# A recommendation tower on eight cores: loads laid out in multiples of 16 partitions, chunk operands in compact tensors, a second load queue, and W1 awaited bank by bank

## The chip, the cores and the metric

One Trainium2 chip, 8 cores. Each core runs the same program on 128 of the 1024 batch rows (BT = 128) and holds all weights; there is no traffic between cores. The metric is the device time in microseconds of the slowest core, as the median of several runs.

## What is computed

For each batch row, 39 embedding rows of 16 floats are looked up (24 fields have tables of 1000 or 1250 rows, 15 have larger ones). Three layers of a compressed interaction network follow, each a sum over all pairs of an original field j and a field k of the layer before, and then a small MLP:

```
e = stack([tbl_f[ids[:, f]] for f in range(39)], axis=1)      # [B, 39, 16]
def cin(X0, Xi, W, b):                                        # W: [128, 39 * Fi]
    return einsum('hjk,bjd,bkd->bhd', W.reshape(H, 39, Fi), X0, Xi) + b[None, :, None]
x1 = cin(e, e, W0, b0);  x2 = cin(e, x1, W1, b1);  x3 = cin(e, x2, W2, b2)
z  = concat([x1.sum(2), x2.sum(2), x3.sum(2)], 1)             # [B, 384]
h  = relu(concat([z, dense], 1) @ W_top1 + b_top1)
y  = relu(h @ W_top2 + b_top2) @ W_top3                       # [B, 1]
```

## The kernel before, in words

A core's columns are (batch row, d) pairs: 128 x 16 = 2048, in 16 groups g of 128 columns, and these in five chunks q (2, 4, 4, 4 and 2 groups; a chunk of 4 groups is 512 columns wide). The order of all work is written out by hand, one instruction stream for each engine, with semaphores between them.

**Lookup.** PE spreads the block indices of four fields over a PSUM bank (`spread_blocks`, L779), DVE (even n) and ACT (odd n, two operations, L481 and L484) turn a bank into one-hot rows, PE multiplies them with the table (`look_up`, L798), DVE picks the row within the block and adds up (`pick_rows`, L623, and `keep_rows`, L632, which counts `small_kept`). Tables of 1000 rows lie on 125 partitions (tables_a, in two loads of 8 and 9 fields), those of 1250 rows on 79 (tables_b). The 15 large tables are gathered by POOL (L412) straight into `emb`. ACT copies 20 fields behind the 39 (`wrapped`, L498), so that field j + delta is found for every delta.

**Weights.** W0 comes as two halves, w0a and w0b, that are added (`w0_folded`, L419 on POOL). W0 and W1 are each split into a rounded part `hi` (ACT, L496 and L500) and a rest `lo` (DVE, L650, for banks 0 to 3 of W1; POOL, L423, for banks 4 to 9; POOL, L425, for W0). W1 has ten banks of 512 columns.

**x0.** PE transposes `emb` (L815) into four banks; ACT copies banks 0 to 2 and DVE bank 3 to SBUF (L503, L658). Chunk 0's products are formed on the chip. For the others SP writes x0 to HBM (`x0_rows`, 59 rows, L389) and reads it back: `l0_left` repeats the 39 rows three times, `l0_right` has for each of three partition groups and seven t the rows shifted by delta = 3t + group (`load_l0`, L378 and L383).

**Layer 0** of a chunk is seven products l0_left x l0_right (`multiply`, L680 on DVE; of chunk 1 three on POOL, L437), a split of each into hi and lo (L530, L688) and three matmuls with W0 (`layer0`, L857). It gives x1 of the chunk (L518, L694).

**Layer 1** of a group g is ten banks of three matmuls with W1 (`layer1`, L882 to L886) into a ring of six PSUM banks. ACT scales half of the banks by x0 (L540), DVE multiplies and adds up the others (L724 to L729), POOL adds ACT's (L455 to L469). `Plan` objects say after which bank of which group each step of the next chunk's layer 0 is put in (`SECOND` for chunk 1, `LATER` for the others). EARLY = 2 products of chunk 1 stand before layer 1. A tail with W2 and the MLP ends the program; its weights are loaded late.

All loads except the gathers are issued by SP, in program order: ids, consts, eye, tables_a, tables_b (L363), W1 in two halves (L366), w0a and w0b, bias, b1.

Of the kernel before, what the change touches and what calls it, by code (L numbers as in the profile page):

```python
# [134 lines left out]
EARLY = 2  # L135
SECOND = Plan({(0, 1): (2,), (0, 3): (3,)},
# [31 lines left out]
WARM = (8, 24, 4, 2)  # L168


def build(nc, a, y_out):
# [8 lines left out]
    x0_rows = nc.dram_tensor("x0_rows", [ROWS, COLS], fp32)  # L180

    ctx = ExitStack()
    with ctx:
# [45 lines left out]
        l0_right = l0_right_all[0:P0, :].rearrange("p (t n) -> p t n", t=NT0)  # L229
# [793 lines left out]
```

## Time and profile before

| | |
|---|---|
| median of 3 runs | 264.0 us (263.28 to 265.88) |
| profiled execution, span of the slowest core (core 5) | 262.3 us; all cores 258.0 to 262.3 |
| PE busy | 197.6 us (75%) |
| DVE busy | 163.2 us (62%) |
| POOL busy | 159.2 us (61%) |
| ACT busy | 125.3 us (48%) |
| chain that ended last | DMA 31%, PE 24%, SP's queue 20%, DVE 19% |
| moved by DMA | 16.58 MB, mean 63 GB/s |

The span runs from the first to the last instruction of a core in one profiled execution; the measured time is that of other executions without a profile and has a little around it. Busy shares are means over the whole span, which has a part with hardly any computing (up to about 95 us) and a part in which PE, DVE and POOL are all nearly full. A wait is named by the engine and line that waited and by what ended the wait.

### The profile page before, as it was taken

To read this page: it belongs to the slowest core of one execution; us is meant where nothing else is said; L and a number is where in the kernel's file an instruction comes from. 1 tells how busy PE (TensorE), PEld (TensorE's weight loads), DVE (VectorE), ACT (ScalarE), POOL (GpSimd) and SP (SyncE) were. 2 spreads that over 40 slices of the span, in tenths; PEclk is the share of its full clock that TensorE was granted. 3 is DMA by queue.
4 is the path that set the end of the run, shared out by engine and by line. 5 is a ranking of instruction groups with operands and counts; after the bars stand their busy time and mean duration, and the time that the engine had idled before them with its cause. 6 is when DMAs were issued, how large, how long until landed. Compare 5 with 4: busy or idle time off the path is not lost.

```text
span 262.3 us, 3194 instructions; the slowest of 8 cores (258.0 to 262.3 us)
## 1 busy us (share of the span) xinstructions
PE 197.6 (75%) x936; PEld 160.9 (61%) x936; DVE 163.2 (62%) x442; ACT 125.3 (48%) x387; POOL 159.2 (61%) x151
## 2 busy tenths in 40 slices
PE   6270001994991019993899999989999999999996
PEld 6270001894870017781676888858888768887895
DVE  2165000688310069962999979999697999988201
ACT  2132000473030058480886578965577763778102
POOL 5771000069400019998599989999999998798100
PEclk9686555598598558999599999999999999999999
DMA  2431039500055511643002641005449500000000
GB/s 34 106 66 25 23 103 290 162 7 6 34 117 92 88 52 42 86 82 82 12 0 47 94 85 53 0 2 47 67 89 310 214 1 2 1 0 0 2 0 1
DMA packets 9206, 16.58 MB, mean 63 GB/s; under 512 B 1246, under 2 KB 5373, under 8 KB 8805
## 3 DMA queue, kind: packets, MB, share of 16 engines
q1 hardware_dynamic: 8709, 16.26, 26.8%
q0 software_dynamic: 480, 0.12, 0.8%
q8 instruction: 7, 0.11, 0.2%
q14 instruction: 10, 0.08, 0.1%
HBM read 15.96 MB, written 0.42 MB: 62 GB/s over the span
## 4 chain that ended last, share of the span: by engine, by line
DMA 31%; PE 24%; SPq 20%; DVE 19%; issue 3%; POOL 2%; ACT 0%; DVEq 0%; POOLq 0%
DMA l_right<-x_rows 22%; SPq L366 9%; DVE acc L729 8%; DMA b_rows<-in_b 6%; DVE products L680 5%; PE y_ps L882 5%; SPq L383 5%; PE y_ps L883 5%; PE y_ps L886 5%; PE y_ps L939 3%; DMA x_rows<-x_place 3%; SPq L363 2%; SPq L361 2%; DVE w_lo L650 2%; DVE products_lo L688 2%
## 5 line engine op out<-in xcount | busy, mean ns | idle before, releaser
L540 ACT ACTIVATE scaled<-y_ps,x_t 128x128 f32<-128x128 f32 x296 | 84.9, 377 | 35.2 <-PE y_ps L886 34.9
L729 DVE SCALAR_TENSOR_TENSOR acc<-y_ps,x_t,acc 128x128 f32<-128x128 f32 x296 | 83.0, 339 | 6.7 <-PE y_ps L886 6.3
L455 POOL TENSOR_TENSOR scaled<-scaled 128x512 f32<-128x512 f32 x58 | 80.6, 1389 | 10.6 <-ACT scaled L540 5.3
L882 PE MATMUL y_ps<-w_hi,x_hi 128*128 128x512 f32 (+1 forms) x160 | 68.1, 425 | 6.0 <-DVE acc L729 5.9
L883 PE MATMUL y_ps<-w_lo,x_hi 128*128 128x512 f32 (+1 forms) x160 | 63.5, 397 | 0.0
L886 PE MATMUL y_ps<-w_hi,x_lo 128*128 128x512 f32 (+1 forms) x160 | 63.2, 395 | 0.0
L882 PEld LDWEIGHTS y_ps<-w_hi,x_hi 128*128 128x128 f32 x160 | 30.9, 193 | 15.1 <-DVE acc L729 8.2
L680 DVE TENSOR_TENSOR products<-l_left,l_right 117x512 f32<-117x512 f32 (+1 forms) x25 | 22.0, 882 | 27.8 <-DMA l_right<-x_rows 27.8
L883 PEld LDWEIGHTS y_ps<-w_lo,x_hi 128*128 128x128 f32 x160 | 31.1, 194 | 6.7 <-issue 0.2
L886 PEld LDWEIGHTS y_ps<-w_hi,x_lo 128*128 128x128 f32 x160 | 30.8, 192 | 6.8
L530 ACT ACTIVATE products_hi<-products 117x512 fp32r<-117x512 f32 (+1 forms) x28 | 16.5, 594 | 27.4 <-DVE products L680 27.2
L857 PE MATMUL x_ps<-products_hi,w_hi 117*128 117x512 f32 (+1 forms) x28 | 11.4, 409 | 19.6 <-DVE products_lo L688 19.4
L688 DVE TENSOR_TENSOR products_lo<-products,products_hi 117x512 fp32r<-117x512 f32 (+1 forms) x28 | 23.3, 834 | 0.0
L419 POOL TENSOR_TENSOR w_sb<-products 117x896 f32<-117x896 f32 x1 | 2.1, 2080 | 33.6 <-DMA products<-in_w0b 33.6
L437 POOL TENSOR_TENSOR products<-l_left,l_right 117x512 f32<-117x512 f32 x3 | 4.7, 1584 | 29.3 <-DMA l_right<-x_rows 29.3
L798 PE MATMUL g_ps<-w_sb,scaled 79*128 79x256 f32 x4 | 2.0, 664 | 25.2 <-DMA w_sb<-in_tables_b 25.2
L857 PEld LDWEIGHTS x_ps<-products_hi,w_hi 117*128 117x128 f32 x28 | 5.4, 192 | 24.1 <-issue 19.1
L496 ACT ACTIVATE w_hi<-g_sb 128x512 fp32r<-128x512 f32 (+1 forms) x10 | 5.3, 605 | 28.3 <-DMA g_sb<-in_w 28.3
L412 POOL DMA_INDIRECT l_right<-in_tbl,ids_sb x15 | 14.5, 963 | 6.2 <-issue 3.8
L798 PEld LDWEIGHTS g_ps<-w_sb,scaled 79*128 79x128 f32 x4 | 1.2, 323 | 25.5 <-issue 25.4
L623 DVE TENSOR_TENSOR products<-g_ps,pick_b 128x512 f32<-128x512 f32 x1 | 0.7, 691 | 24.1 <-PE g_ps L798 24.1
L798 PE MATMUL y_ps<-w_sb,scaled 125*128 125x128 f32 (+1 forms) x42 | 10.5, 414 | 5.8 <-DMA w_sb<-in_tables_a 5.8
(113 smaller groups left out, 283.1 us busy)
## 6 DMA issues: line engine op xcount, KB each, us to landing
l_right<-x_rows SPq DMA_DIRECT2D x6, 546.0 KB
w_sb<-in_w SPq DMA_DIRECT2D x1, 2496.0 KB, 13.5
g_sb<-in_w SPq DMA_DIRECT2D x1, 1280.0 KB, 34.5
g_sb<-in_w SPq DMA_DIRECT2D x1, 1216.0 KB, 16.0
l_right<-x_rows SPq DMA_DIRECT2D x6, 156.0 KB
l_right<-x_rows SPq DMA_DIRECT2D x3, 273.0 KB
x_place<-in_wt SPq DMA_DIRECT2D x1, 768.0 KB, 18.5
l_left<-x_rows SPq DMA_DIRECT2D x3, 234.0 KB
```

Source lines behind the costliest of these rows:

```text
L366: sp.dma_start(w1_sb[:, cols], a["w1"][:, cols]).then_inc(w1_loaded[k], 16)
L412: pool.indirect_dma_start(out=emb[:, n, :], out_offset=None, in_=a[f"tbl_{ORDER[n]}"], in_offset=bass.IndirectOffsetOnAxis(ap=ids_sb[:, n: ...
L455: nc.gpsimd.tensor_tensor(total, total, scaled[:, k, n, :], ALU.add).then_inc(pool_step, 1)
L530: nc.scalar.activation(products_hi[:, part % HRING, 0:WIDTH[q]], products[:, t, 0:WIDTH[q]], ACT.Copy).then_inc(products_hi_made, 1)
L540: end = nc.scalar.activation(scaled[:, g % 2, i, m * H:(m + 1) * H], y_ps[:, (NBANK * g + n) % YRING, m * H:(m + 1) * H], ACT.Copy, scale= ...
L680: nc.vector.tensor_tensor(out, left, right, ALU.mult).then_inc(products_made, 1)
L688: nc.vector.tensor_tensor(products_lo[:, part % HRING, 0:WIDTH[q]], products[:, t, 0:WIDTH[q]], products_hi[:, part % HRING, 0:WIDTH[q]].b ...
L729: nc.vector.scalar_tensor_tensor(into, y, x, into, ALU.mult, ALU.add).then_inc(stepped, 1)
L857: mm(out, w0_hi[:, t, :], hi, start=t == 0, stop=False)
L882: mm(out, hi, w1_hi[:, cols], start=True, stop=False)
L883: mm(out, hi, w1_lo[:, cols], start=False, stop=False)
L886: mm(out, lo, w1_hi[:, cols], start=False, stop=True).then_inc(y_made, 1)
```

## The change

- **Partitions.** tables_a goes from 125 to 128 partitions, tables_b from 79 to 80, w0a and w0b from 117 to 128, x0 from 59 to 60 rows; the added rows are padding. The tables come from the host in the order of the partitions, so each partition reads one run.
- **Chunk operands.** Instead of one `x0_rows` tensor of 2048 columns there is a tensor for each chunk, as wide as the chunk. Delta becomes t + 7 x group, so that a partition's seven right-hand rows follow each other in HBM, and in SBUF `l0_right` is packed to the chunk's width. l0_left is loaded by three DMAs. Chunk 1's load has two parts (t below 3, the rest) in place of three.
- **Second queue.** consts, eye, bias and b1 are issued by ACT, ahead of its first work. SP issues ids, tables, w0a, w0b, and then W1 in four parts (2, 2, 3 and 3 banks).
- **W0** is folded by DVE after the lookups, not by POOL. **W1:** DVE makes `lo` of six banks (0 to 5), all ahead of its copies of x0; POOL of four. ACT rounds four banks, then wraps `emb`, then rounds the others. PE waits for each bank of W1 where group 0 first uses it, and for W0's lo part at chunk 1's first matmul; before, it waited for all of it ahead of layer 1.
- **Order.** All six index spreads come ahead of the lookups (three before). DVE copies x0 banks 1 and 3, ACT 0 and 2. EARLY is gone; chunk 1's products are put into group 0 after banks 5, 7 and 9. The warm-up matmuls are 28 and 12 in place of 24 and 4.

```
-PB = -(-RB // VB)                 +PB = 16 * -(-RB // (16 * VB));  PA_PAD = 128
-SPREAD_AHEAD = 3                  +SPREAD_AHEAD = N_BC
-ROWS = F + ND * NT0 - 1           +ROWS = F + ND * NT0
-LOADS = {1: (0, 2, 4, NT0)}       +LOADS = {1: (0, 3, NT0)};  W1_PARTS = ((0, 2), (2, 4), (4, 7), (7, 10))
-NBANK_DVE = 4                     +NBANK_DVE = 6
-EARLY = 2
-SECOND = Plan({(0, 1): (2,), (0, 3): (3,)},
-              {(0, 0): (0, 1), (0, 2): (2,), (0, 4): (3, 4), (0, 6): (5, 6)},
-              {(0, 1): (0,), (0, 3): (1,), (0, 5): (2, 3), (0, 7): (4,), (0, 9): (5,), (1, 1): (6,)},
-              {(0, 6): (0,), (0, 8): (1,), (1, 0): (2,), (1, 1): (3,), (1, 2): (4,), (1, 3): (5,), (1, 5): (6,)},
-              (1, 4), (1, 5), (1, 7))
+SECOND = Plan({(0, 5): (0,), (0, 7): (1,), (0, 9): (2, 3)},
+              {(0, 6): (0,), (0, 8): (1,), (1, 0): (2, 3), (1, 2): (4,), (1, 3): (5,), (1, 5): (6,)},
+              {(0, 9): (0,), (1, 1): (1, 2), (1, 3): (3, 4), (1, 5): (5,), (1, 6): (6,)},
+              {(0, 9): (0,), (1, 1): (1,), (1, 2): (2,), (1, 4): (3,), (1, 5): (4,), (1, 6): (5,), (1, 8): (6,)},
+              (1, 8), (1, 9), (1, 9))
-WARM = (8, 24, 4, 2)              +WARM = (8, 28, 12, 2)
-x0_rows = nc.dram_tensor("x0_rows", [ROWS, COLS], fp32)
+x0_rows = [None] + [nc.dram_tensor(f"x0_rows{q}", [ROWS, WIDTH[q]], fp32) for q in range(1, Q)]
-l0_right = l0_right_all[0:P0, :].rearrange("p (t n) -> p t n", t=NT0)
+l0_right = [l0_right_all[0:P0, 0:NT0 * w].rearrange("p (t n) -> p t n", t=NT0) for w in WIDTH]
...
 # SP
-for k, cols in enumerate((slice(0, NBANK // 2 * N), slice(NBANK // 2 * N, F * H))):
-    sp.dma_start(w1_sb[:, cols], a["w1"][:, cols]).then_inc(w1_loaded[k], 16)
 sp.dma_start(w0a_sb, a["w0a"]).then_inc(w0_loaded, 16)
 sp.dma_start(w0b_sb, a["w0b"]).then_inc(w0_loaded, 16)
+for k, (n0, n1) in enumerate(W1_PARTS):
+    cols = slice(n0 * N, min(n1 * N, F * H))
+    sp.dma_start(w1_sb[:, cols], a["w1"][:, cols]).then_inc(w1_loaded[k], 16)
...
-sp.dma_start(left, bass.AP(x0_rows, at, [[0, ND], [COLS, F], [1, w]])).then_inc(l0_loaded[q][0], 16)
+for delta in range(ND):
+    sp.dma_start(l0_left[F * delta:F * (delta + 1), q % 2, 0:w], x0_rows[q][0:F, :]).then_inc(l0_loaded[q][0], 16)
...
-    sp.dma_start(right[F * delta:F * (delta + 1), t0:t1, :],
-                 bass.AP(x0_rows, (delta + ND * t0) * COLS + at, [[COLS, F], [ND * COLS, t1 - t0], [1, w]])
+    sp.dma_start(l0_right[q][F * delta:F * (delta + 1), t0:t1, :],
+                 bass.AP(x0_rows[q], (NT0 * delta + t0) * w, [[w, F], [w, t1 - t0], [1, w]])
...
 # DVE
+dve.wait_ge(w0_loaded, 32)
+nc.vector.tensor_tensor(w0_sb[:, :, :], w0a_sb[0:P0], w0b_sb[0:P0], ALU.add).then_inc(w0_folded, 1)
-split_w1(range(3))
-for y in (3,):
+split_w1(range(NBANK_DVE))
+for y in (1, 3):
...
 # ACT
+for k, (n0, n1) in enumerate(W1_PARTS):
+    act.wait_ge(w1_loaded[k], 16)
+    for n in range(n0, n1):
+        ...
+    if k == 1:
+        act.wait_ge(small_kept, 1 + [f1 >= ROWS - F for _, f1, _, _ in GROUPS].index(True))
+        nc.scalar.activation(emb[:, F:ROWS, :], emb[:, 0:ROWS - F, :], ACT.Copy).then_inc(wrapped, 1)
...
 # PE, in layer1(g, n)
+if g == 0 and n < NBANK_DVE:
+    pe.wait_ge(w1_lo_made, n + 1)
+if g == 0 and n >= NBANK_DVE:
+    pe.wait_ge(w1_lo_rest_made, n - NBANK_DVE + 1)
```

## Rows read from the trace of the kernel before

**Rows 1.** Waits over the whole span: engine, line, tile, releaser: us in total, times, longest.

```profile
POOL w_sb L419 <- DMA products<-in_w0b: 33.6, 1, 33.6
...
ACT w_hi L496 <- DMA g_sb<-in_w: 28.3, 2, 27.1
DVE products L680 <- DMA l_right<-x_rows: 27.8, 3, 19.0
...
PE g_ps L798 <- DMA w_sb<-in_tables_b: 25.2, 1, 25.2
```

**Rows 2.** SP queue in order of time: start us, us, line, transfer, count.

```profile
13.70 23.25 SPq L366 DMA_DIRECT2D g_sb<-in_w  x2
...
102.38 1.34 SPq L383 DMA_DIRECT2D l_right<-x_rows  x3
```

**Rows 3.** Stretches: busy us (and instructions) of each engine, granted PE clock, DMA share, GB/s.

```profile
22.00:36.00 14.00, 0.00 (x0) 0.00 (x0) 1.07 (x2) 0.00 (x0) 0.00 (x0) 0.50 0.07 23
38.00:46.00 8.00, 0.95 (x2) 0.84 (x3) 0.00 (x0) 0.00 (x0) 0.00 (x0) 0.50 1.00 289
64.00:68.00 4.00, 4.00 (x17) 3.67 (x17) 2.83 (x7) 0.38 (x1) 4.00 (x3) 0.50 0.07 23
104.00:120.00 16.00, 16.00 (x69) 12.44 (x67) 11.50 (x36) 9.98 (x34) 14.75 (x14) 1.00 0.53 86
178.00:182.00 4.00, 4.00 (x19) 3.24 (x18) 4.00 (x12) 2.54 (x9) 3.77 (x4) 1.00 0.44 46
```

**Rows 4.** The chain that ended last, the store of x0: start us, us.

```profile
61.64 7.40 DMA x_rows<-x_place
```

**Rows 5.** DVE in order of time, from 95 us on; idle before in brackets.

```profile
95.07 0.34 DVE L724 SCALAR_TENSOR_TENSOR acc<-y_ps,x_t,b_rows 128x128 f32<-128x128 f32 x1
...
114.62 0.35 DVE L724 SCALAR_TENSOR_TENSOR acc<-y_ps,x_t,b_rows 128x128 f32<-128x128 f32 x1
...
123.08 1.65 DVE L680 TENSOR_TENSOR products<-l_left,l_right 117x512 f32<-117x512 f32 x1 [7.34 <-DMA l_right<-x_rows]
...
198.51 0.42 DVE L680 TENSOR_TENSOR products<-l_left,l_right 117x256 f32<-117x256 f32 x1 [1.49 <-DMA l_right<-x_rows]
```

**Rows 6.** ACT in order of time, the first one-hot pair.

```profile
7.02 0.72 ACT L484 ACTIVATE scaled<-scaled,consts 125x512 f32<-125x512 f32 x1
```

**Rows 7.** PE in order of time, up to layer 1.

```profile
11.75 2.05 PE L798 MATMUL y_ps<-w_sb,scaled 125*128 125x128 f32 x8 [4.42 <-DMA w_sb<-in_tables_a]
...
57.30 1.91 PE L815 MATMUL y_ps<-eye,l_right 128*59 128x128 f32 x16
...
74.47 0.50 PE L882 MATMUL y_ps<-w_hi,x_hi 128*128 128x512 f32 x1
```

**Rows 8.** Groups by line in the first 60 us: busy us, mean ns, idle before.

```profile
L632 DVE TENSOR_REDUCE l_right<-products 128x64 f32<-128x512 f32 (+3 forms) x9 | 7.9, 892 | 0.0
...
L496 ACT ACTIVATE w_hi<-g_sb 128x512 fp32r<-128x512 f32 (+1 forms) x10 | 5.3, 605 | 28.3 <-DMA g_sb<-in_w 28.3
...
L623 DVE TENSOR_TENSOR products<-y_ps,pick_a 128x512 f32<-128x512 f32 x4 | 2.8, 692 | 7.5 <-PE y_ps L798 7.5
```

**Rows 9.** DVE in order of time, 55 to 64 us.

```profile
55.09 5.59 DVE L650 TENSOR_TENSOR w_lo<-g_sb,w_hi 128x512 fp32r<-128x512 f32 x3
60.61 1.00 DVE L658 COPY x_place<-y_ps 59x512 f32<-59x512 f32 x1
...
63.24 0.68 DVE L650 TENSOR_TENSOR w_lo<-g_sb,w_hi 128x512 fp32r<-128x512 f32 x1
```

**Rows 10.** POOL in order of time.

```profile
20.12 0.94 POOL L412 DMA_INDIRECT l_right<-in_tbl,ids_sb  x1 [0.27 <-issue]
...
56.74 9.27 POOL L423 TENSOR_TENSOR w_lo<-g_sb,w_hi 128x512 fp32r<-128x512 f32 x6
65.98 2.09 POOL L425 TENSOR_TENSOR w_lo<-w_sb,w_hi 117x896 fp32r<-117x896 f32 x1
...
97.62 4.67 POOL L437 TENSOR_TENSOR products<-l_left,l_right 117x512 f32<-117x512 f32 x3 [29.29 <-DMA l_right<-x_rows]
```

More of the change, by code:

```diff
@@ L290, in build @@
         w0_loaded = sem("w0_loaded")
-        w1_loaded = [sem(f"w1_loaded{k}") for k in range(2)]
+        w1_loaded = [sem(f"w1_loaded{k}") for k in range(len(W1_PARTS))]
         bias_loaded = sem("bias_loaded")
@@ L307, in build @@
         x0_kept = sem("x0_kept")
-        x0_stored = [sem(f"x0_stored{k}") for k in range(2)]
+        x0_stored = [None] + [sem(f"x0_stored{q}") for q in range(1, Q)]
         x0_t_made = sem("x0_t_made")
@@ L472, in _ @@
         def _(act):
+            act.dma_start(consts[:, :], a["consts"]).then_inc(consts_loaded, 16)
+            act.dma_start(eye[:, :], a["eye"]).then_inc(eye_loaded, 16)
+            act.dma_start(bias[:, 0:3 + C1 + C2], a["bias"]).then_inc(bias_loaded, 16)
+            act.dma_start(b1_rows[:, :], bass.AP(a["b1"].tensor, 0, [[0, 128], [1, H]])).then_inc(bias_loaded, 16)
             act.wait_ge(warm_made, 1)
@@ L488, in _ @@
                                  ACT.Copy).then_inc(spread_made, 1)
[L489 to L498 removed]
+            nc.scalar.activation(spread[:, 1:, :].rearrange("k t (i j) -> k t i j", j=F),
+                                 bass.AP(eye, 0, [[128, ROWS], [1, NT0], [NT0, ND], [1, F]]), ACT.Copy).then_inc(spread_made, 1)
+            for k, (n0, n1) in enumerate(W1_PARTS):
+                act.wait_ge(w1_loaded[k], 16)
+                for n in range(n0, n1):
+                    cols = slice(n * N, min(n * N + N, F * H))
+                    nc.scalar.activation(w1_hi[:, cols], w1_sb[:, cols], ACT.Copy).then_inc(w1_hi_made, 1)
+                if k == 1:
+                    act.wait_ge(small_kept, 1 + [f1 >= ROWS - F for _, f1, _, _ in GROUPS].index(True))
+                    nc.scalar.activation(emb[:, F:ROWS, :], emb[:, 0:ROWS - F, :], ACT.Copy).then_inc(wrapped, 1)
             act.wait_ge(w0_folded, 1)
             nc.scalar.activation(w0_hi[:, :, :], w0_sb[:, :, :], ACT.Copy).then_inc(w0_hi_made, 1)
[L501 removed]
+            for y in (0, 2):
                 act.wait_ge(x0_turned, y + 1)
@@ L678, in multiply @@
                 else:
-                    out, left, right = products[:, t, 0:w], l0_left[:, q % 2, 0:w], l0_right[:, t, 0:w]
+                    out, left, right = products[:, t, 0:w], l0_left[:, q % 2, 0:w], l0_right[q][:, t, :]
                 nc.vector.tensor_tensor(out, left, right, ALU.mult).then_inc(products_made, 1)
@@ L705, in _ @@
             sum_x1(0)
-            for t in range(EARLY):
-                multiply(1, t)
             dve.wait_ge(x0_t_kept, 2)
@@ L850, in layer0 @@
                 part = NT0 * (q - 1) + t
+                if part == 0:
+                    pe.wait_ge(w0_lo_made, 1)
                 if t == 0:
@@ L986 @@
                              np.arange(128)[:, None] // D == np.arange(SB)], axis=1).astype(np.float32)
-    tables_b = [np.asarray(inputs[f"tbl_{f}"]) for f in FIELDS_B]
+    tables_a = np.stack([np.asarray(inputs[f"tbl_{f}"]).reshape(PA, VA * D) for f in FIELDS_A], axis=1)
+    tables_b = np.stack([np.asarray(inputs[f"tbl_{f}"]) for f in FIELDS_B], axis=0)
+    tables_b = np.concatenate([tables_b, tables_b[:, :PB * VB - RB]], axis=1).reshape(NB, PB, VB * D).transpose(1, 0, 2)
     arrays = {
@@ L990 @@
         "eye": np.eye(128, dtype=np.float32),
-        "tables_a": np.concatenate([np.asarray(inputs[f"tbl_{f}"]) for f in FIELDS_A]),
-        "tables_b": np.concatenate(tables_b + [tables_b[0][:PAD_B]]),
-        "w0a": w0a.reshape(P0, NT0, H),
-        "w0b": w0b.reshape(P0, NT0, H),
+        "tables_a": np.concatenate([tables_a, tables_a[:PA_PAD - PA]]),
+        "tables_b": tables_b,
+        "w0a": np.concatenate([w0a.reshape(P0, NT0, H), np.zeros((128 - P0, NT0, H), W0.dtype)]),
+        "w0b": np.concatenate([w0b.reshape(P0, NT0, H), np.zeros((128 - P0, NT0, H), W0.dtype)]),
         "w1": W1.transpose(2, 1, 0).reshape(H, F * H),
```

75 lines of the change are left out of this document (26 added, 49 removed).

## The prediction

> **What bounds the kernel now.** I read the waits first. Four of them are 25 to 34 us long in total, and each ends on a transfer: the fold of W0 on POOL, the rounding of W1 on ACT, the lookups in the 1250-row tables on PE, the chunk products on DVE [rows 1]. Up to 123 us no engine is the bound; what is late is a load. The SP queue shows why the first three are late: SP stands 23.25 us in the issue of the two W1 halves, from 13.7 to 37 us [rows 2], and all that is behind them waits too. The windows say what moved in that time: from 22 to 36 us share 0.07 and 23 GB/s, so one engine of 16 was carrying tables_b, which has 79 partitions. As soon as W1 (128 partitions) is in flight the share is 1.00 at 289 GB/s. The store of x0 (59 rows) is again one engine: 64 to 68 us, 0.07 and 23 GB/s [rows 3], and its first part takes 7.4 us from issue to landing [rows 4].
>
> The Trainium skill (DMA: Bandwidth & Descriptors, section "Why a DMA increments its semaphore by 16 and not by 1") has the number of engines as the largest up to 16 that divides the slowest dimension of both sides: 1 for 79 and 59, 16 for 128 and 80, 15 for 60. The trace agrees for 79 and 59 with its 0.07; for 80 and 60 no run here shows it yet.
>
> Later, DVE stands 19.0 us in `multiply(1, 0)` [rows 1], 7.34 in `multiply(2, 0)` and 1.49 in `multiply(4, 0)` [rows 5], until the chunk's operands have come at 86 GB/s and share 0.53 (46 GB/s where the packets are 1 KB) [rows 3]. The first is the worst: the EARLY products stand in DVE's queue ahead of layer 1, so DVE reads no bank and PE stops when its six banks are full.
>
> **Part 1, up to x0.** After the change tables, W0 and W1 are 512 + 576 + 560 + 896 + 2496 KB, 5.16 MB (from the shapes), with 128 or 80 partitions. At 289 GB/s [rows 3] they take 17.9 us; begun at 3 us, the tables have come by 9, W0 by 12, W1 by 21. The bound on the other side is tables_b on one engine as now, 25 us; I take the W1 row, as 80 is a multiple of 16 like 128. The four small loads on ACT's queue cost ACT some 2 us before its first work, which a wait for the first spread bank hides.
>
> Next late is the lookup chain. All six index spreads now come first. ACT's first pair of operations ends at 7.74 us [rows 6]; with a spread and another pair (taken as 1.85) the one for n = 3 ends at 9.6, and the last spread lets PE begin lookups at 10. The first group takes 2.05 [rows 7], so DVE picks from 12 on. Seven picks of 512 columns at 0.69 and two short ones are 5.6 us, the nine reductions 7.9 [rows 8]: 13.5 us, to 25.5.
>
> Then on DVE, in order: the W0 fold, the bias scaling, six splits of W1, and only then copies y = 1 and 3 of x0. Here the change puts new work in front of x0. A split of 512 columns takes 0.68 us at 63.24, but three took 5.59 together beside POOL's [rows 9]. The fold has 896 columns: 0.68 x 896/512 = 1.2 alone, 2.1 by POOL's operation of that size [rows 10]; I take 1.3, since POOL has hardly begun. With the bias, 26.9. POOL's four splits wait for bank 6 of W1 to be rounded: ACT rounds banks 0 to 3, waits for the seventh `small_kept` (about 23.8), wraps, and rounds at 0.54 each (10 in 5.3 [rows 8]), so POOL starts at 26, splits for 6.1 (six take 9.27) and makes w0_lo in 2.1 [rows 10], to 34. Until 34 DVE's splits take about 1.7 each, 4.2 of them; the other 1.8 take 0.6 each: 35.1. Two copies at 0.95 (1.00 [rows 9], overlapped): x0 is kept at 37.0 us, now at 61.6 [rows 4]. Bounds: no split slowed, 32.4; every one slowed and PE's lookups slow too, 41. I stand near the middle because the rows beside POOL are the nearest.
>
> The Trainium skill (SBUF — State Buffer, section "Who interferes with whom") says that a VectorE instruction with two SBUF inputs and a GpSimd one that reads SBUF shut each other out for a whole instruction. By that rule no split on DVE is free of it while POOL splits, which speaks against this move; the trace agrees with 5.59 us for three against 0.68 for one.
>
> Covers: PE's transposes begin when the picks and 28 warm-up matmuls are through, about 26.5, and take 1.9 [rows 7]; 12 more warm-ups end at 31, before x0 is kept. POOL's last gather is issued at 20.1 us as now [rows 10]; it would have to land after 33 to matter. ACT's own two copies end by 29. PE's clock is 0.50 in the first-chunk matmuls now [rows 3], after a gap on PE; the gap stays, so I take nothing off them.
>
> **Part 2, x0 to layer 1.** Now 61.6 to 74.47, 12.9 us [rows 4, 7]. The same chain stays, less 0.8, as the low part of x0 (a DVE operation with two SBUF inputs) no longer runs beside POOL's splits: layer 1 at 49.1. The waits for W1 and W0, now bank by bank, find all of it done by 36 and cost nothing; uncovered, each would hold PE, and behind it ACT and DVE, for one split of 1.7.
>
> **Part 3, layer 1 to g = 2.** DVE starts g = 2 at 114.62, 40.1 us after PE's first layer 1 [rows 5, 7]. Of that DVE works from 95.07 on: 19.5 us [rows 5]. After: 1.5 until bank 1 is there, the same 19.5, two products more that were done before it (2.5; between 0.7 and 1.7 each), 0.7 for first banks that PE paces: 24.2, so g = 2 at 73.3. This needs the first part of the chunk load by layer 1 + 5 = 54, the second by 59.
>
> Cover: the loads. The store of 60 rows, 120 KB: 7.4 if one engine as now [rows 4]; on all engines 7.4 less 5.2 (120 KB at 23 GB/s) plus 0.4, 2.6, which I take (5 us more would still find the first part in time). SP issues six DMAs, so bytes flow from about 40.8. At what rate? Low end 86 GB/s, high end 289 [rows 3]. Runs grow from 2 KB to 6, 8 and 14 KB, and rows stand 2 KB apart in place of 8 KB. 86 GB/s at 2 KB and 46 at 1 KB are 42 and 45 packets a us, with the engines half idle: the time goes per packet, or per row of 8 KB of which a part is read. Both shrink. At three partitions each the 39 rows of a DMA fill 13 engines; 13/16 of the W1 rate is 235 GB/s, which I take. Then 1.92 MB land by 49, in time. POOL's three products (4.67 [rows 10]) end at 54; `multiply(1, 3)` at about 60.7 frees the buffer, the second chunk's 1.68 MB take 7.1 + 2 and land at 70, and `multiply(2, 0)` is due at 74.4. Down to 147 GB/s that holds.
>
> **Part 4, the rest.** From 114.62 to 262.3 is 147.7 us; less the stalls of 7.34 and 1.49 [rows 5], 138.9. The LATER plan is the same, and POOL begins layer 1 some 5 us behind DVE, where it is 7 behind now (102.3 against 95.07 [rows 5, 10]), so it doesn't become the bound.
>
> **Sum.** Span 73.3 + 138.9 = 212.2 us. The profiled span is 262.3 and the median 264.0, so 1.7 us lie around it: 213.9, say **214 us**, 50 less. x0 earlier 24.6, part 2 0.8, part 3 15.9, stalls 8.8.
>
> **Rival A, chunk loads stay at 86 GB/s.** Either the runs aren't merged (a view of 39 x 7 x 512 with overlapping rows), or it was not the size of packets that held them. Price: 1.92 MB land at 40.8 + 22.4 = 63.2; POOL's products end at 67.9; from there g = 2 is 12.3 us away (102.3 to 114.62 now [rows 5, 10]): 80.2, 6.9 late. The next load takes 20.7 as now (102.38 to 123.08 [rows 2, 5]), to 88.6, 7.3 late; the last chunk's 1.5 stay. 15.7 more: **230 us**. Chance 0.17, as no row shows reads of this tensor at another pitch or run.
>
> The Trainium skill (DMA: Bandwidth & Descriptors, section "Specifications") puts the smallest transfer for line rate at 512 B; by it 2 KB packets have nothing to gain from becoming 14 KB, which gives rival A's time. The trace has 86 GB/s at 2 KB, far under the 289 of W1, so it doesn't agree that 2 KB suffices.
>
> **Rival B, the front comes out otherwise.** With no collision on DVE x0 is kept at 32.4 and part 3 may be 2 us shorter: **207** or less, chance 0.07. With all of it slow x0 is at 41 and part 3 three longer: **221** or more, chance 0.06.
>
> **Rival C, slower than before.** The compact tensors put a chunk's 60 rows into 120 KB, and 13 engines read overlapping runs of it at once; if they queue at the same few places of HBM, the rate r (GB/s) falls. The losses are 1917/r - 15.5 us at chunk 1, 1677/r - 11.4 at chunk 2 and 1677/r - 18.9 at chunk 3 (its window now is 20.9 us): 5271/r - 45.8. They reach the 50 us of the gain at r = 55. At the lowest rate of such reads, 46 GB/s [rows 3], the loss is 69 us and the time **283 us**. Against it: with the same overlap it is 86 now, and fewer packets ask less. Chance 0.02.
>
> **Chances and range.** Forecast 0.68 (207 to 221), A 0.17, B 0.13, C 0.02. Range 205 to 231: it takes in A and all but the edges of B. About 1% is what a measurement of this kernel can tell from no change. Faster by more: 0.97; within: 0.01; slower: 0.02.
>
> **What would show it.** Right: share near 1 from 3 to 21 us, with SP's issues short; the x0 stores begin near 37; splits of 1.7 us on DVE; layer 1 at 49; no wait of DVE on a chunk load over 1 us, and these loads over 150 GB/s; g = 2 near 73; 139 us from there to the end. Wrong: `multiply(1, 3)`, POOL's first product or `multiply(2, 0)` waiting for DMA (A); x0 far from 37 (B); or the 139 us growing, since PE, DVE and POOL, no longer held up by stalls, meet one another more; that would put the time above 221.

## The result and the profile after

The changed kernel takes **239.05 us** (238.36 to 240.14, 6 runs) against 264.24 for the kernel before (263.28 to 265.88, 6 runs): ratio 0.905, 95% interval 0.900 to 0.911, a gain of 25 us where 50 were forecast (214 us, range 205 to 231). Some executions, of the kernel before too, show a lower granted clock on two or four cores of one half and take 7 to 13 us longer, and are counted apart below. The profiled execution spans 236.6 us on its slowest core, core 2; cores 0 to 3 span 235.3 to 236.6 us and cores 4 to 7 225.8 to 229.1, where before the eight lay between 258.0 and 262.3, with neither half behind.

The page of the kernel after, transfers in 40 slices of 5.9 us (first row: busy share of the DMA engines in tenths, 9 is 90% or more):

```profile
DMA  5998000038804720000482000499000000000000
GB/s 101 234 341 243 7 0 0 0 83 179 162 19 90 175 60 0 3 1 0 92 178 36 3 0 0 118 319 359 10 1 0 1 3 0 1 0 3 1 0 0
DMA packets 4811, 16.70 MB, mean 71 GB/s; under 512 B 1484, under 2 KB 2174, under 8 KB 4315
```

The loads do what was forecast: the tables, W0 and W1 are in after 4 of 40 slices (24 us), and no stretch at share 0.07 is left of [rows 3]. The stores of x0, now of 60 rows (120 KB each), land 2.1 us after their issue on core 2, where the first one took 7.4 [rows 4]. SP's queue on core 2 (start, us) has nothing of the 23.25 us of [rows 2]:

```profile
4.95 3.46 SPq L368 DMA_DIRECT2D g_sb<-in_w  x4
...
49.82 1.70 SPq L387 DMA_DIRECT2D x_rows<-x_place  x4
```

The chunk loads run at 196 GB/s where [rows 3] had 86. Stretch 46 to 55 us of core 5 (busy us and instructions of PE, PEld, DVE, ACT, POOL; PE clock, DMA share, GB/s):

```profile
46.00:55.00 9.00, 9.00 (x40) 7.13 (x41) 1.81 (x7) 2.38 (x7) 0.00 (x0) 0.72 0.82 196
```

A mean share of 0.82 is what 13 busy engines of 16 give (0.81), though single windows of 2 us reach 0.90 on this core. The Trainium skill (DMA: Bandwidth & Descriptors, section "Why a DMA increments its semaphore by 16 and not by 1") takes the largest number up to 16 that divides the slowest dimension, 13 for 39 rows; the trace's mean share agrees. On core 2 the rate is lower, 156 to 186 GB/s from 52 to 62 us. DVE waits for no chunk load any more, and POOL's first product still does, for 17.2 to 18.6 us. So the stalls of [rows 1] and [rows 5] on transfers are all gone, yet half of the forecast is missing. DVE in order of time on core 2 shows two new losses, one in the front ("remote" is a releaser that the profile can't name; no core signals another here):

```profile
24.56 1.29 DVE L622 TENSOR_TENSOR products<-y_ps,pick_a 128x512 f32<-128x512 f32 x2 [9.21 <-remote]
...
37.42 1.08 DVE L652 TENSOR_TENSOR w_sb<-products 117x896 f32<-117x896 f32 x1
...
38.54 9.48 DVE L649 TENSOR_TENSOR w_lo<-g_sb,w_hi 128x512 fp32r<-128x512 f32 x6
...
47.95 1.85 DVE L659 COPY x_place<-y_ps 60x512 f32<-60x512 f32 x2
```

and one between layer 1 and g = 2, where DVE waits for PE at every second bank (core 2):

```profile
72.99 1.75 DVE L688 TENSOR_TENSOR products_lo<-products,products_hi 117x512 fp32r<-117x512 f32 x1
79.09 0.35 DVE L722 SCALAR_TENSOR_TENSOR acc<-y_ps,x_t,b_rows 128x128 f32<-128x128 f32 x1 [4.36 <-PE y_ps L890]
...
85.35 1.13 DVE L727 SCALAR_TENSOR_TENSOR acc<-y_ps,x_t,acc 128x128 f32<-128x128 f32 x4 [3.64 <-PE y_ps L890]
...
92.31 1.13 DVE L727 SCALAR_TENSOR_TENSOR acc<-y_ps,x_t,acc 128x128 f32<-128x128 f32 x4 [1.76 <-PE y_ps L890]
...
98.43 0.35 DVE L722 SCALAR_TENSOR_TENSOR acc<-y_ps,x_t,b_rows 128x128 f32<-128x128 f32 x1 [0.70 <-PE y_ps L890]
```

Core 5 has the second loss but not the first. Its picks begin ten microseconds earlier:

```profile
14.65 0.69 DVE L622 TENSOR_TENSOR products<-y_ps,pick_a 128x512 f32<-128x512 f32 x1 [2.86 <-PE y_ps L796]
...
28.66 1.08 DVE L652 TENSOR_TENSOR w_sb<-products 117x896 f32<-117x896 f32 x1
29.78 9.48 DVE L649 TENSOR_TENSOR w_lo<-g_sb,w_hi 128x512 fp32r<-128x512 f32 x6
```

And the kernel before had the same lateness. Its second pick on core 3, and on core 5:

```profile
24.93 0.69 DVE L623 TENSOR_TENSOR products<-y_ps,pick_a 128x512 f32<-128x512 f32 x1 [10.88 <-remote]
```

```profile
15.76 0.69 DVE L623 TENSOR_TENSOR products<-y_ps,pick_a 128x512 f32<-128x512 f32 x1 [1.23 <-PE y_ps L798]
```

There it cost nothing, since every core then waited for tables_b until 45 us. The change took this cover away.

The times at which PE's semaphore counts in the trace say what was late. In the changed kernel PE's first lookup ends at 16.42 us on core 2 and its signal stands at 24.54; on core 5 the two are 14.61 and 14.62. For cores 0 to 3 this delay is 7.0 to 10.7 us, for cores 4 to 7 it is 0.01 to 0.02.

### The profile page after: what moved, and what is told of

It is laid out like the page before. It is cut to its first block, busy times and chain, and to the rows that moved or that the text cites. A ratio compares the mean times of both kernels' runs of the same rounds, so it can differ in the third digit from the quotient of the medians.

```text
span 236.6 us, 3256 instructions; the slowest of 8 cores (225.8 to 236.6 us)
## 1 busy us (share of the span) xinstructions
PE 201.8 (85%) x960; PEld 163.9 (69%) x960; DVE 168.1 (71%) x446; ACT 123.5 (52%) x386; POOL 156.3 (66%) x148
## 3 DMA queue, kind: packets, MB, share of 16 engines
q1 hardware_dynamic: 3738, 16.23, 26.4%
## 4 chain that ended last, share of the span: by engine, by line
PE 34%; POOL 30%; DVE 21%; issue 5%; another core or an unknown queue 4%; DMA 3%; ACT 2%; POOLq 0%; ACTq 0%; DVEq 0%
POOL scaled L449 20%; PE y_ps L890 5%; PE y_ps L886 5%; PE y_ps L887 5%; DVE acc L727 5%; DVE w_lo L649 4%; PE y_ps L940 4%; DVE l_right L631 3%; DVE products_lo L688 3%; POOL scaled L453 3%; DMA eye<-in_eye 3%; POOL scaled L459 3%; DVE products L680 3%; PE x_ps L843 2%
## 5 line engine op out<-in xcount | busy, mean ns | idle before, releaser
L727 DVE SCALAR_TENSOR_TENSOR acc<-y_ps,x_t,acc 128x128 f32<-128x128 f32 x296 | 83.2, 339 | 14.8 <-PE y_ps L890 14.3
L886 PE MATMUL y_ps<-w_hi,x_hi 128*128 128x512 f32 (+1 forms) x160 | 66.9, 418 | 0.3 <-ACT x_hi L516 0.3
L688 DVE TENSOR_TENSOR products_lo<-products,products_hi 117x512 fp32r<-117x512 f32 (+1 forms) x28 | 24.2, 871 | 0.0
L857 PE MATMUL x_ps<-products_hi,w_hi 117*128 117x512 f32 (+1 forms) x28 | 12.1, 431 | 11.3 <-DVE products_lo L688 11.3
L680 DVE TENSOR_TENSOR products<-l_left,l_right 117x512 f32<-117x512 f32 (+1 forms) x25 | 21.4, 860 | 0.0
L409 POOL DMA_INDIRECT l_right<-in_tbl,ids_sb x15 | 14.4, 957 | 7.0 <-issue 4.3
L418 POOL TENSOR_TENSOR w_lo<-g_sb,w_hi 128x512 fp32r<-128x512 f32 (+1 forms) x4 | 6.6, 1689 | 15.9 <-ACT w_hi L493 15.9
L431 POOL TENSOR_TENSOR products<-l_left,l_right 117x512 f32<-117x512 f32 x3 | 4.6, 1573 | 18.6 <-DMA l_right<-x_rows 18.6
L453 POOL TENSOR_TENSOR scaled<-scaled 128x256 f32<-128x256 f32 x16 | 13.2, 827 | 1.3
L441 POOL TENSOR_TENSOR diag<-x_t,consts 128x312 f32<-128x312 f32 x15 | 13.2, 878 | 1.1 <-PE g_ps L901 1.1
L459 POOL TENSOR_TENSOR scaled<-scaled,acc 128x256 f32<-128x256 f32 x15 | 11.6, 776 | 1.4 <-DVE acc L727 0.3
L901 PE MATMUL g_ps<-diag,x 128*128 128x320 f32 x32 | 11.4, 439 | 1.0 <-POOL x L463 1.0
L763 PEld LDWEIGHTS y_ps<-eye 128*128 128x128 f32 x84 | 11.4, 219 | 0.3
```

What stands on the lines that cost most here:

```text
L453: nc.gpsimd.tensor_tensor(total[:, 0:2 * H], total[:, 0:2 * H], total[:, 2 * H:], ALU.add).then_inc(pool_step, 1)
L459: nc.gpsimd.tensor_tensor(total[:, 0:2 * H], total[:, 0:2 * H], acc[:, k, :, :].rearrange("c i h -> c (i h)"), ALU.add).then_inc(pool_step, 1)
L680: nc.vector.tensor_tensor(out, left, right, ALU.mult).then_inc(products_made, 1)
L688: nc.vector.tensor_tensor(products_lo[:, part % HRING, 0:WIDTH[q]], products[:, t, 0:WIDTH[q]], products_hi[:, part % HRING, 0:WIDTH[q]].b ...
L727: nc.vector.scalar_tensor_tensor(into, y, x, into, ALU.mult, ALU.add).then_inc(stepped, 1)
L857: mm(out, w0_hi[:, t, :], hi, start=t == 0, stop=False)
```

## The experiments

The first four ran together on one chip (kernel before there: 264.0 us), the next four on a second (264.4), the last four on a third (264.1).

**e1: the old plan of layer 0.** `SECOND` is the plan that places chunk 1's layer 0 work in groups 0 and 1.

```
+EARLY = 2
-SECOND = Plan({(0, 5): (0,), ...
+SECOND = Plan({(0, 1): (2,), (0, 3): (3,)}, ...      (as before)
...
             sum_x1(0)
+            for t in range(EARLY):
+                multiply(1, t)
```

> The changed kernel with the order of chunk 1's layer 0 as it was before the change: EARLY = 2 products ahead of layer 1 and the old SECOND plan. Theory (lockstep): under the new plan PE's layer 0 matmuls of chunk 1 stand in PE's queue at the very bank at which DVE makes what they need, so PE and DVE wait for each other by turns through groups 0 and 1, 36.9 us from PE's first layer 1 to g = 2 on DVE where I forecast 24.2. The chunk's first load part has landed by then (no DVE wait for it in the changed kernel), so the old plan costs no wait and gives 24 to 27 us: 10 to 13 us less, about 227. Rival (the two groups are slow because DVE and POOL lock each other, or because POOL starts late, and not by the plan): 35 us or more stays, time 236 to 241. Rival 2 (the load isn't there in time): DVE waits over 3 us for a DMA in its first products, and the gain is under 8 us.

Two of six executions gave 227.74 and 228.58 us, 11 below the changed kernel; four, counted apart, gave 239.25 to 239.62, and in these the other two cores of the late half span 224.3 to 226.9 us, as they do in the first two. From layer 1 to g = 2 core 2 now takes 21.0 us and cores 3 and 5 take 21.4 (core 3: 62.0 to 83.3), where the changed kernel takes 36.9, 35.7 and 36.7. DVE on core 3, with 0.2 us of waits for PE left in it:

```profile
62.24 1.28 DVE L681 TENSOR_TENSOR products<-l_left,l_right 117x512 f32<-117x512 f32 x2
...
75.11 1.00 DVE L689 TENSOR_TENSOR products_lo<-products,products_hi 117x512 fp32r<-117x512 f32 x1
76.04 0.34 DVE L725 SCALAR_TENSOR_TENSOR acc<-y_ps,x_t,b_rows 128x128 f32<-128x128 f32 x1
...
83.32 0.35 DVE L725 SCALAR_TENSOR_TENSOR acc<-y_ps,x_t,b_rows 128x128 f32<-128x128 f32 x1
```

Of the 15.9 us on core 2, 4.6 come back: g = 2 to the end takes 142.7 us here and 138.1 in the changed kernel. The second loss is the new plan's. Its `split_lo` and `layer0` have product t at the same bank or one or two later: (0, 9) and (0, 9) for t = 0, (1, 1) and (1, 1) for t = 1. PE meets the matmul of t before DVE has made its low part, the banks behind it come late, and DVE waits for them. In the old plan four to six banks lie between. PE's waits for the low parts on core 2 in this stretch (us, times, longest), in the changed kernel and then in e1:

```profile
PE x_ps L857 <- DVE products_lo L688: 10.7, 5, 6.2
```

```profile
PE x_ps L860 <- DVE products_lo L689: 0.3, 1, 0.3
```

The longest one costs more than itself. PE stands from 68.6 to 74.9 us on core 2, and the clock it is then granted is 0.50 (1.2 GHz) where it had been 1.00. From 75 to 83 us it does a matmul every 0.43 us in place of 0.23. In e1 it doesn't stop for long and keeps 1.00 (core 2, the changed kernel and then e1):

```profile
74.88 0.77 PE L857 MATMUL x_ps<-products_hi,w_hi 117*128 117x512 f32 x1 [6.24 <-DVE products_lo L688]
...
75.00:83.00 8.00, 6.16 (x14) 4.39 (x15) 2.61 (x6) 2.17 (x6) 6.81 (x7) 0.50 0.85 183
```

```profile
75.00:82.00 7.00, 7.00 (x32) 5.79 (x32) 6.84 (x22) 4.75 (x16) 6.49 (x7) 1.00 0.74 163
```

What comes back is not due to an early g = 2: in e9 core 1 begins g = 2 at 77.7 us and takes 138.2 from there, in e1 core 1 begins it at 83.3 and takes 142.6. It goes with the old plan. In e1 POOL's products end at 69.7 us on core 2, and when DVE begins g = 2 (82.1) POOL has only begun to add up g = 1; from there PE and ACT wait for POOL's sums (PE 5.8 us, ACT 11.1). In the changed kernel POOL has ended g = 1 by g = 2. That this is the whole of the 4.6 us is argued from these rows and not tested.

**e2: W1 loaded after the lookups.** To see whether the busy DMA engines hold up the front.

```
+            sp.wait_ge(looked_up, len(GROUPS))
             for k, (n0, n1) in enumerate(W1_PARTS):
```

and ScalarE copies the wrapped rows before it awaits W1.

> The changed kernel with the four W1 loads issued only when PE has finished all lookups, and ACT's wrap of emb ahead of its rounding of W1. In the changed kernel cores 0 to 3 begin DVE's picks at 22 to 25 us, with PE's signals arriving in a burst, cores 4 to 7 at 14 to 16; the 16 DMA engines are full until about 24 us. Theory (full DMA engines hold up the signals between engines on that die): all eight cores begin picks at 14 to 17 us, the two dies end within 3 us of each other, the slowest core keeps x0 at 41 to 45 us instead of 50, and the time falls by 5 to 8 us to about 232, although W1 now lands only at 31 to 34 us. Rival (that die is slow for another reason, such as the second queue): the picks of cores 0 to 3 still begin past 20 us, and with W1 late as well the time is 239 to 246.

235.47 us (234.57 to 236.31). On core 1 the DMA engines are nearly idle from 14 to 24 us, share 0.06, and the picks are as late as ever:

```profile
14.00:24.00 10.00, 5.30 (x30) 5.05 (x29) 0.75 (x1) 2.39 (x4) 5.66 (x6) 1.00 0.06 9
```

```profile
25.19 1.29 DVE L622 TENSOR_TENSOR products<-y_ps,pick_a 128x512 f32<-128x512 f32 x2 [9.59 <-remote]
```

So it is not the traffic. The time falls by 3.6 us all the same, and DVE's splits show where: on core 1 they begin at 39.15 us, 3.2 ahead of POOL's, and the six take 3.69 us in place of 9.48.

**e3: x0 kept before the splits.**

```
-            split_w1(range(NBANK_DVE))
             for y in (1, 3):
...
             for t in range(NT0):
                 multiply(0, t)
+            split_w1(range(NBANK_DVE))
```

> The changed kernel with DVE's six splits of W1 moved from ahead of its two copies of x0 to behind the seven products of chunk 0. Theory (the splits stand on the path to x0): they take 9.5 us ahead of the copies beside POOL's splits; without them x0 is kept 8 to 9.5 us earlier, and behind the products they run alone at 0.68 us each, 4.1 us, in a gap of DVE of 5.8 us in which PE does chunk 0's matmuls. Layer 1 starts 7 to 9 us earlier, time 230 to 232. Rival (layer 1 then waits for W1's lo parts, or chunk 1's load comes too late for its place): layer 1 starts under 4 us earlier, or the gain is lost in waits of DVE or PE before g = 2; time 235 to 239.

229.23 us (228.93 to 230.14), ratio 0.870 (0.867 to 0.872), 9.8 us less. DVE's copies on core 3 wait only for PE's transposes, and the splits, after POOL's are through, cost little:

```profile
40.33 1.93 DVE L658 COPY x_place<-y_ps 60x512 f32<-60x512 f32 x2 [1.59 <-PE y_ps L813]
...
47.05 3.69 DVE L649 TENSOR_TENSOR w_lo<-g_sb,w_hi 128x512 fp32r<-128x512 f32 x6
```

**e4: one load queue.** The four small loads go back to SP's queue, `consts` and `eye` right behind `ids`, the others behind W1.

> The changed kernel with the second queue undone: consts and eye go out on SP right behind ids, bias and b1 behind W1. Theory A (full DMA engines hold the signals up): cores 0 to 3 still begin picks past 20 us. Theory B (the second queue does it): they begin at 14 to 17 us and the time falls by 6 to 9 us. Apart from that eye, which in the changed kernel lands at 6.6 to 8.5 us because it shares the engines with the tables, lands at about 4 to 5 us ahead of them, and one-hot rows begin 2 to 3 us earlier; bias and b1 land at about 24 us, before DVE needs them. So by A the time is 236 to 239, by B 229 to 233.

Five executions gave 237.67 to 239.89 us, the sixth, counted apart, 246.44: no change. On cores 0 to 3 the second pick is as late (24.0 to 25.4 us). On cores 4 to 7 picks begin at 12.0 to 12.5 us in place of 14.0 to 16.2, as `eye` is there at 4.9 us and not at 6.9 (core 5). These cores' last pick ends at 25.7 to 26.4 us in place of 28.0 to 30.0. The second queue costs the front 2 to 4 us where nothing else is late, and nothing on the cores that set the time.

**e5 and e6: what made the chunk loads slow.** Both keep the changed transfers, of 39 partitions each (the 112 and 37 in the expectation of e6 are slips), and change only the distance of x0's rows in DRAM: 64 bytes more than a row in e5, so that packets are 2 KB again, and 8 KB in e6, as before the change.

```
-    ... nc.dram_tensor(f"x0_rows{q}", [ROWS, WIDTH[q]], fp32) ...
+    ... nc.dram_tensor(f"x0_rows{q}", [ROWS, WIDTH[q] + 16], fp32) ...   (e5)
+    ... nc.dram_tensor(f"x0_rows{q}", [ROWS, 2048], fp32) ...            (e6)
```

> The changed kernel with the DRAM rows that hold x0 for a chunk set 64 bytes apart (a row of 14 KB is broken into seven pieces of 2 KB, with 64 bytes unused between them); nothing else changes. In the changed kernel the loads of the first chunk of layer 0 moved at 175 to 215 GB/s, before at 86. Theory A (the number and size of the packets made the difference: 2 KB before, 14 KB after): the loads fall back towards 86 GB/s, the second part of the first chunk lands some 15 us later, about 27 us after the stores, and VectorE or GpSimd wait for it before layer 0; time 239 to 250 us. Theory B (the distance between the rows made it: 8 KB before, 2 KB after): they stay at 175 GB/s or more, and the time stays at 239 us.

> The changed kernel with the rows of x0 set 8 KB apart in DRAM, as they were before; a packet is then 2 KB as before, and the partition layout (ranges of 112 rather than 37 partitions to a transfer) stays as changed. Theory A (packet size): as slow as the run with the rows 64 bytes further apart, near 86 GB/s. Theory B (distance): slow here, near 86 GB/s, and fast in that run. Theory C (neither; what made the loads slow was something else of the old layout, such as 13 transfers to a chunk or what ran beside them): fast in both, 175 GB/s or more, and the time stays at 239 us.

e5: 238.18 us (237.88 to 238.59). e6: 250.17 us (248.80 to 250.18). The load of chunk 1 on core 5, e5 and then e6:

```profile
46.00:55.00 9.00, 9.00 (x40) 7.09 (x39) 1.60 (x6) 2.37 (x7) 0.00 (x0) 0.71 0.80 201
```

```profile
50.00:64.00 14.00, 12.71 (x58) 9.89 (x56) 4.93 (x16) 5.82 (x20) 0.00 (x0) 0.86 0.63 89
```

Packets of 2 KB reach 201 GB/s from rows 2 KB apart and 89 from rows 8 KB apart; the two runs have the same 7502 packets. Theory B holds: the distance of the rows was it, the length of the runs nothing. Only these distances were run (2 KB, 2 KB and 64 bytes, 8 KB), so where between them the rate falls, and why, stays open. The Trainium skill (DMA: Bandwidth & Descriptors, section "Specifications") puts the smallest transfer for line rate at 512 B; with 2 KB as good as 14 KB the trace of e5 agrees, where the 86 GB/s of before seemed to speak against it.

**e7: gathers after the lookups.**

```
             pool.wait_ge(ids_loaded, 16)
+            pool.wait_ge(looked_up, len(GROUPS))
             for n in range(NS, F):
```

> The changed kernel with GpSimd's indirect gathers of the large tables issued only once TensorE has signalled its last lookup; nothing left out. On cores 0 to 3 VectorE's second pick began at 24 to 25 us in every run so far, on cores 4 to 7 at 14 to 16, and on cores 0 to 3 it began when the last gather was landing. Theory A (TensorE's signals on cores 0 to 3 are held up while gathers are under way): picks begin at 14 to 16 us on all eight cores and end at 27 to 29. Theory B (it is a fixed delay of cores 0 to 3, or has to do with the loads): they begin at 24 to 25 on cores 0 to 3 as before. The gathers themselves land later, about 22 us after the last lookup is signalled, so that x0 and with it the whole kernel comes later or at most as early: with A x0 at 48 to 52 us on all cores and 236 to 245 us in all, with B over 250 us.

238.67 us (238.43 to 239.12). Picks begin at 14.1 to 16.3 us on all eight cores and end at 28.3 to 30.4, and every signal of a lookup stands within 0.02 us of the lookup's end. Theory A holds: signals of PE come late on the one half of the chip while POOL's gathers are under way. All cores now span 231.0 to 236.6 us. The gain is lost again, as the last gather is issued at 42.6 (core 2), and x0 waits for that:

```profile
16.33 0.69 DVE L623 TENSOR_TENSOR products<-y_ps,pick_a 128x512 f32<-128x512 f32 x1 [2.85 <-PE y_ps L797]
...
31.45 3.75 DVE L650 TENSOR_TENSOR w_lo<-g_sb,w_hi 128x512 fp32r<-128x512 f32 x6
...
47.14 1.02 DVE L660 COPY x_place<-y_ps 60x512 f32<-60x512 f32 x1 [11.95 <-PE y_ps L814]
```

**e8: both findings together**, the edits of e1 and e3.

> The changed kernel with both findings taken together: VectorE keeps x0 before it splits its banks of W1, and the plan of layer 0 of the second chunk is the old one (two products ahead of group 0, old places). My theory: the first gave 9.8 us, the second 11.0 in the executions where all clocks were alike, they lie one behind the other on the path, so 239.1 - 20.8 = 218 us, 217 to 220; a pair of cores may fall to a lower clock as in the run of the old plan alone, which would give 228 to 230 in those executions. Rival: with x0 10 us earlier the split banks of W1 (or GpSimd's, which begin after them) come late for layer 1, and half of the gain is given back: 223 to 226.

**220.75 us** (219.78 to 221.72, 8 runs), 18.3 less than the changed kernel and 16% less than before. The late cores span 216.8 to 218.3 us, the others 207.8 to 211.9. Core 3 begins layer 1 at 50.5 and g = 2 at 75.4; the rest takes 142.8. The gain falls 2.5 short of 20.8. From layer 1 to g = 2 it takes 24.9 us where e1 took 21.4, and DVE now has a wait for the chunk load in it (core 3):

```profile
53.50 1.29 DVE L680 TENSOR_TENSOR products<-l_left,l_right 117x512 f32<-117x512 f32 x2 [1.74 <-DMA l_right<-x_rows]
```

**e9: POOL folds W0 again.**

```
+            pool.wait_ge(w0_loaded, 32)
+            nc.gpsimd.tensor_tensor(w0_sb[:, :, :], w0a_sb[0:P0], w0b_sb[0:P0], ALU.add).then_inc(w0_folded, 1)
             for n in range(NBANK_DVE, NBANK):
...
-            dve.wait_ge(w0_loaded, 32)
-            nc.vector.tensor_tensor(w0_sb[:, :, :], w0a_sb[0:P0], w0b_sb[0:P0], ALU.add).then_inc(w0_folded, 1)
```

> The changed kernel with one part undone: GpSimd folds W0, as before the change, behind its gathers; VectorE no longer does. In the changed kernel VectorE's fold took 1.08 us and stood between its last pick and its splits of W1, on the path. Theory: the path loses 1.1 us, 238.0 us (237.5 to 238.5). Rival: the port or the start of GpSimd's own splits makes VectorE's picks or splits longer by as much, 239.1 us; GpSimd itself has over 15 us of idle time there.

235.69 us, but from 232.42 to 238.56; in the profiled execution cores 0 and 1 span 218.9 and 215.9 us, cores 2 and 3 of the same half 226.5 and 228.5. Ratio to the kernel before 0.897 (0.892 to 0.902). More than the fold's 1.1 us is gone on some cores and not on others. DVE's and POOL's splits on core 0:

```profile
27.94 3.69 DVE L651 TENSOR_TENSOR w_lo<-g_sb,w_hi 128x512 fp32r<-128x512 f32 x6
```

```profile
28.17 8.27 POOL L420 TENSOR_TENSOR w_lo<-g_sb,w_hi 128x512 fp32r<-128x512 f32 x4 [4.31 <-ACT w_hi L495]
```

and on core 3 of the same execution:

```profile
30.50 9.61 DVE L651 TENSOR_TENSOR w_lo<-g_sb,w_hi 128x512 fp32r<-128x512 f32 x6
```

```profile
30.74 6.36 POOL L420 TENSOR_TENSOR w_lo<-g_sb,w_hi 128x512 fp32r<-128x512 f32 x4 [7.30 <-ACT w_hi L495]
```

On core 3 the two take turns, 1.5 to 1.8 us for most DVE splits; on core 0 DVE runs all six at 0.68 and POOL's first lasts 4.59. Without the fold DVE is first by 0.2 us, and six cores went at 3.7 us, two (2 and 3) at 9.6. In the changed kernel POOL is first by 0.7 to 0.8 us, and all eight cores take 9.5.

**e10: tables_b as 79 partitions and one.**

```
-            sp.dma_start(tab_b, a["tables_b"]).then_inc(tab_b_loaded, 16)
+            sp.dma_start(tab_b[0:79], a["tables_b"][0:79]).then_inc(tab_b_loaded, 16)
+            sp.dma_start(tab_b[79:80], a["tables_b"][79:80]).then_inc(tab_b_loaded, 16)
```

> The changed kernel with the 560 KB load of tables_b issued as one transfer of 79 partitions and one of the 80th; its bytes, its place in the queue and its runs of 7 KB stay. Before the change it had 79 partitions and the traffic fell to 23 GB/s at a DMA share of 0.07 between 20 and 34 us, which is one engine of 16. Theory A (a count of partitions that 16 doesn't divide puts the transfer on one engine): the load takes 553 KB / 23 GB/s = 24 us on that engine, what is queued behind it on the same engine waits too; the first lookup in tables_b comes at 30 to 34 us in place of about 15, x0 some 10 us later on the slowest core, 246 to 254 us, and cores 4 to 7 as late as 0 to 3. Theory B (it was the runs of 2 KB in the old layout of the tables, not the count of partitions): the load stays at 200 GB/s or more and the time at 239 us.

246.07 us (245.59 to 246.84), all cores alike. PE's wait on core 2, and that core's stretch from 30 us on:

```profile
PE g_ps L797 <- DMA w_sb<-in_tables_b: 17.6, 1, 17.6
```

```profile
30.00:35.00 5.00, 0.00 (x0) 0.00 (x0) 0.00 (x0) 0.00 (x0) 0.00 (x0) 0.50 0.06 27
```

One engine again. The same bytes in the same 7 KB runs are 7 us of the whole, by nothing but the count of partitions; and this wait hides the late signals once more. The expectation's rule, that any count which 16 doesn't divide leaves one engine, is too narrow: the chunk loads have 39 rows and a share of 0.82.

**e11: W1 awaited as a whole.**

```
-                act.wait_ge(w1_loaded[k], 16)
+                if k == 0:
+                    for kk in range(len(W1_PARTS)):
+                        act.wait_ge(w1_loaded[kk], 16)
```

> The changed kernel with ScalarE awaiting all four loads of W1 before its first rounding (no waiting bank by bank); nothing else changes. On core 2 ScalarE reached that wait at 21.2 us with all of W1 landed by then or within a microsecond; on core 5 it went from 17.3 to 19.9 with 2.4 us of waits. What follows the first four banks, the copy of the wrapped rows, waits for a pick until 26.9 or 35.6 us. Theory: no change, 238.7 to 239.5 us, as the wait for the pick hides it on every core. Rival: ScalarE's roundings run into the picks and the whole front comes 1 to 3 us later.

239.1 us (five executions 238.38 to 239.61; one, counted apart, 251.63). Awaiting W1 bank by bank gives nothing here. On this chip cores 4 to 7 were the late ones (picks from 21.7 to 25.3 us; on 0 to 3 from 14.1 to 16.1).

**e12: e8 with POOL folding W0, and W1 rounded before the wrapped rows are copied.**

> The best version so far (x0 kept before the splits of W1; the old plan of layer 0 for the second chunk, 220.75 us) with two more edits: GpSimd folds W0, and ScalarE rounds all banks of W1 before it copies the wrapped rows, so that nothing of W1 stands between the last pick and ScalarE's copies of x0, and GpSimd's splits begin at about 28 us in place of 38. Theory: 1.1 us from the fold and up to 1 us from ScalarE's copies of x0, 218.7 us (218 to 219.7). Rival 1: nothing comes of it, since TensorE's transposes, not VectorE or ScalarE, set when x0 is kept, 220.5 to 221. Rival 2: GpSimd's splits now run beside the picks and stretch them as they stretched VectorE's splits (1.58 against 0.62 us apiece): the picks end up to 5 us later, 222 to 225.

Seven of eight executions gave 220.67 to 221.90 us, the eighth, counted apart, 231.34. There is no gain on e8: rival 1. On a late core (core 5) DVE stands ready and waits for PE's transposes, which wait for the last pick; POOL's splits are over in time and win nothing:

```profile
40.34 1.90 DVE L658 COPY x_place<-y_ps 60x512 f32<-60x512 f32 x2 [1.86 <-PE y_ps L815]
```

## Why the prediction was wrong

The direction and the stalls' end were right; the size was not, and 239.05 us lies above the range, which ended at 231. Step by step, on core 2:

- **Loads of the front: right.** Share about 0.9 or more from 3 to 21 us, SP's issues short, W1 in time. The count of partitions was the cause (e10).
- **Picks: wrong, the first failed step.** "DVE picks from 12 on" to 25.5; they begin at 24.56 and end at 37.4: +11.9 us. I took the lookups' pace from PE's rows, and never set the cores of before beside one another: DVE's second pick at 24.9 on core 3 and 15.8 on core 5 stood in that trace, under a wait that ended 20 us later. On core 5, where no signal is late, the picks end at 28.7, 3.2 above my 25.5, and that is the small loads on the second queue, to which I had given no cost on the path: with `eye` on the first queue picks begin at 12.0 and end at 26.2 (e4, core 5). On the cores that set the time it is hidden under the late signals, so the step that failed there is when the signals come, and not how fast DVE picks (12.9 us against 13.5). Who hides whom was asked of each new step and not of what had been hidden before.
- **Fold and splits: small miss.** 1.08 against 1.3, and 9.5 against 8.2 for the six, as POOL's began with DVE's. The price of a turn (1.7) was right. x0 is kept at 49.8 us, not 37.0.
- **x0 to layer 1: right.** 11.7 us against 12.1.
- **Layer 1 to g = 2: wrong, the second failed step.** "After: 1.5 until bank 1 is there, the same 19.5, two products more ...: 24.2"; it took 36.9, +12.7. The term of 0.7 "for first banks that PE paces" was all that I gave to waits for PE. DVE waits for PE 15.1 us in this stretch on core 2 (8.6 at L727 and 6.5 at L722, of which 1.4 is the wait for bank 1 that I had), PE 10.7 us for DVE's low parts, and then runs 8 us at half the clock. I costed what DVE does under the new plan and not when PE's queue meets it, though `split_lo` and `layer0` of `SECOND` in the diff have the places. With the old plan the stretch takes 21.0 (e1).
- **Chunk loads: slower than forecast, and enough.** 196 GB/s on core 5 and 156 to 186 on core 2, against 235. On core 2 chunk 1 is complete at 66.7 us, 15.0 after its first load is issued, where I had 8.2. I left open "per packet, or per row of 8 KB"; it is the row (e5, e6). Rival A did not come: DVE waits for no chunk load. One of the signs that I had named for A did, POOL's first product waiting for DMA (18.6 us), without A's loss: in e1 POOL waits 17.0 us for the same load, and the stretch takes 21.0.
- **The rest: right in size, in part by luck.** 138.1 us against 138.9. I let POOL begin some 5 us behind DVE and not become the bound; in the changed kernel the slow stretch before g = 2 gives POOL the time to catch up. Without it (e1) the rest takes 142.7, as PE, DVE and POOL meet one another more, which the prediction named as a way to be wrong.

The sum closes: 212.2 + 12.8 (x0) - 0.4 (to layer 1) + 12.7 (to g = 2) - 0.7 (the rest) = 236.6, the profiled span of core 2. Rival B had the right place for half of the miss, but priced only splits and slower lookups, up to 41 us for x0.

Still open: why one half of a chip gets PE's signals late while gathers run and the other doesn't. e7 shows the condition, not the mechanism. Nor was a plan tried that keeps both the 21.0 us and the 138.1.

## What to carry to other kernels

Before pricing the end of a wait, look at what runs under it on every core: the steps it hides have never been on the path, and one of them may be late. When work on two engines is placed bank by bank, leave several banks between the maker's place and the taker's (here four to six did, none to two did not), or their queues wait for one another in turn. For a transfer, look at the count of partitions and the distance of rows in DRAM first; between 2 and 14 KB the run's length made no difference here.

## What the runs showed of the hardware

- While POOL issued its 15 indirect gathers (3 to 22 us) and until some 3 us later, what PE signalled reached DVE and ACT late on four cores: 0 to 3 in the profiles of the two kernels, of e1 to e6 and of e8, 4 to 7 in those of e9 to e12. With the gathers moved (e7) it did so on none. The first lookup's signal was 7.0 to 10.7 us late in the changed kernel and up to 12.5 in e4. In the changed kernel on core 2 five signals of lookups came within 0.32 us of one another (24.54 to 24.86) though PE's rows have them from 14.4 on.
- Rows 8 KB apart in DRAM: 89 GB/s. Rows 2 KB (+ 64 bytes) apart, same packets: 201 GB/s.
- DVE's splits of W1 (two operands in SBUF) beside POOL's: turns, mostly of 1.5 to 1.8 us each, where POOL began first (eight cores of eight in the changed kernel); where DVE did by 0.2 us (e9), turns on two cores of eight and on six DVE at 0.68 each and POOL's first stretched from 1.3 to 4.6. The Trainium skill (SBUF — State Buffer, section "Who interferes with whom") calls the shared port an exclusive lock; the trace agrees, and shows DVE keeping it over six instructions.
- PE's granted clock was 1.00 in layer 1 of group 0, and 0.50 from 75 to 83 us after PE had stood for 6.2 us (core 2 of the changed kernel); in e1, without such a stop, it stayed at 1.00.
- `eye` on the second queue, beside the table loads: there at 6.9 us; ahead of them on the first: 4.9 (core 5).
